# Spline layers of a graph network: the four multiples of a tile's gathered features made by ScalarE as scaled copies, where VectorE made them in one product

## The chip, the cores and the metric

The kernel runs on one core of one Trainium2 chip. The metric is the device time of one execution in microseconds. Three executions of the kernel before gave 17418.46, 17422.82 and 17439.84 us; the median, 17422.82 us, is the time before.

## The reference, cut to what matters

Four residual blocks follow each other on a graph of 12500 nodes with 32 features each and 212500 edges that are sorted by their destination: a tensor product layer, a scatter layer, a neighbour mean, and a block of three spline convolutions. The change touches only the last block. One spline convolution computes this (`W` holds 64 matrices of 32 x 32, and `basis` and `wi` come from the three attributes of an edge):

```python
z = jnp.einsum('nc,kco->nko', x, W)
msg = jnp.zeros((src.shape[0], W.shape[2]), x.dtype)
for s in range(basis.shape[1]):                       # 8 corners of a 4x4x4 grid of knots
    msg = msg + basis[:, s, None] * z[src, wi[:, s]]
agg = jax.ops.segment_sum(msg, dst, num_segments=n)
cnt = jax.ops.segment_sum(jnp.ones((dst.shape[0],), x.dtype), dst, num_segments=n)
agg = agg / jnp.clip(cnt, 1.0)[:, None]
return agg + x @ R + b
```

An edge's weight for knot (k0, k1, k2) is a product of three one-dimensional hat functions. The kernel splits it into 4 values for k0 and 16 values for (k1, k2), and keeps these 20 numbers for each edge in `basis_d`.

## The kernel before, in words

Stages follow one another with a barrier between them. The spline stage (`stage_spline`, called three times) goes over the edges in 208 groups of 1024 edges: 128 partitions times J = 8 tiles. The loop is written out for U = 4 groups, and runs TRIPS = 52 times; one pass over the edges is enough on this data, so each layer has 208 groups and the three layers 624. All engines run the same loop at the same time and are kept in step by counting semaphores; each engine's order is the order of the code.

What one group needs, engine by engine:

- **SP** (L587 and L588) loads the group's 8 x 20 basis values into `bas[b]`, one of four buffers, once the group four back has released it.
- **POOL** (L598 to L606) issues eight indirect DMAs, one per tile, which gather 128 rows of the feature table into `got[b][:, j, :]`, with the row numbers in `idx[b]` (SBUF). It first waits for `indexed` (ScalarE has written the row numbers) and `scaled` (the buffer is free).
- **DVE** makes `place` (L662, which of 16 nodes an edge belongs to). Then, for each tile, it makes `spot` (L670, the product of the 16 basis values and `place`, 128 x 256 elements, both inputs in SBUF), and between the tiles it adds the results of the group two back to the accumulator `agg` (L637, one input in PSUM). Last it waits for all eight gathers and makes `xk` (L675), the four multiples of the features of all eight tiles, in one product of 128 x 1024 elements, with both inputs in SBUF.
- **PE** waits for `scaled` (L708), then for each tile's `spot` (L710), and multiplies `xk` by `spot` into four PSUM banks, two tiles to a bank (L711). After the eighth tile it waits until ScalarE has moved all four banks out (L715), and folds the group with the weights (L694, 16 matmuls in four column groups).
- **ACT** copies each of the four banks to `kept` (L625, 128 x 512) when PE has finished it, and then writes the row numbers for the group three ahead to `idx` (L611, 128 x 8).

So ScalarE may run up to three groups behind POOL (AHEAD = 3 for `idx`, U = 4 for `got` and `bas`), and `xk`, `spot`, `place` and `kept` have two buffers each.

Of the kernel before, what the change touches and what calls it, by code (L numbers as in the profile page):

```python
# [7 lines left out]
ALU = mybir.AluOpType  # L8
# [4 lines left out]
P = 128  # L13
J = 8
# [68 lines left out]
def bc(ap, shape, axis):  # L83
    return ap.unsqueeze(axis).broadcast_to(shape)
# [464 lines left out]
def stage_spline(nc, ctx, tag, table, basis_d, weight, agg, iota_c, idx_all, rel_all, base_all, passes_all):  # L549
# [28 lines left out]
    with nc.Block() as block:  # L578
        @block.sync
        def _(sp):  # L580
            sp.dma_start(wt[:, :, :], weight.rearrange("(k q) c o -> (q c) k o", q=4)).then_inc(weight_loaded, 16)
            with sp.Fori(0, passes_of(sp)) as p:
                with sp.Fori(0, TRIPS) as it:
                    for b in range(U):
                        m = sp.snap((p * TRIPS + it) * U + b + 1)

                        sp.wait_ge(scaled, m)  # L587
                        sp.dma_start(bas[b][:, :, :].rearrange("p j w -> p (j w)"),  # L588
                                     bas_v[bass.ds(it * U + b, 1)].rearrange("a p w -> (a p) w"))\
                          .then_inc(loaded[b], 16)  # L590

        @block.gpsimd
        def _(pool):
            with pool.Fori(0, passes_of(pool)) as p:
                with pool.Fori(0, TRIPS) as it:
                    for b in range(U):
                        m = pool.snap((p * TRIPS + it) * U + b + 1)
                        pool.wait_ge(indexed, m)  # L598

                        pool.wait_ge(scaled, m)  # L600
                        pool.sem_inc(started, 1)
                        for j in range(J):
                            pool.indirect_dma_start(  # L603
                                out=got[b][:, j, :], out_offset=None, in_=table[:, :],
                                in_offset=bass.IndirectOffsetOnAxis(ap=idx[b][:, j:j + 1], axis=0))\
                                .then_inc(gathered[b], 16)  # L606

        @block.scalar
        def _(act):
            def index(slot, group):  # L610
                act.activation(idx[slot][:, :], idx_all[:, bass.ds(group * J, J)], ACT.Copy).then_inc(indexed, 1)  # L611

            for b in range(AHEAD):
                act.activation(idx[b][:, :], idx_all[:, J * b:J * b + J], ACT.Copy).then_inc(indexed, 1)
            act.wait_ge(cleared, 2)
            with act.Fori(0, passes_of(act)) as p:
                with act.Fori(0, TRIPS) as it:
                    for b in range(U):
                        m = act.snap((p * TRIPS + it) * U + b + 1)
                        s = (b + 1) % 2  # L620

                        act.wait_ge(folded, m + 2 * p)
                        for r in range(BANKS):
                            act.wait_ge(crossed, (m - 1) * BANKS + r + 1)
                            act.activation(kept[s][:, :, 2 * r * WT:2 * (r + 1) * WT],  # L625
                                           cross[r][:, :, :, :].rearrange("p k t n -> p k (t n)"), ACT.Copy)\
                               .then_inc(moved_out, 1)

                        index((b + AHEAD) % U, it * U + b + AHEAD)

        @block.vector
        def _(dve):
# [16 lines left out]
            chain.do(dve.tensor_copy(base_sb[:, 2 * J:2 * J + T], base_all[:, :]))  # L649
            chain.do(dve.memset(agg[:, :], 0.0))  # L650
            chain.do(dve.tensor_copy(nodes_row[:, :], iota_c[:, 0:WT]))
            dve.sem_inc(scaled, U)
            dve.sem_inc(added, J)
            with dve.Fori(0, passes_of(dve)) as p:
                with dve.Fori(0, TRIPS) as it:
                    for b in range(U):
                        m = dve.snap((p * TRIPS + it) * U + b + 1)
                        s = (b + 1) % 2
                        first = dve.snap((m + 2 * p) * J)
                        use = dve.snap(p * TRIPS + it + 1)  # L660
                        start = starts(it * U + b)
                        dve.tensor_tensor(place[s][:, :, :], bc(nodes_row[:, :], [P, J, WT], 1),  # L662
                                          bc(rel_all[:, bass.ds((it * U + b) * J, J)], [P, J, WT], 2), ALU.is_equal)\
                           .then_inc(placed, 1)
                        dve.wait_ge(folded, m + 2 * p)
                        add(0, s, first, start[0])
                        dve.wait_ge(loaded[b], use * 16)
                        dve.wait_ge(placed, m)
                        for j in range(J):
                            dve.tensor_tensor(spot[s][:, j, :, :], bc(bas[b][:, j, 4:20], [P, K12, WT], 2),  # L670
                                              bc(place[s][:, j, :], [P, K12, WT], 1), ALU.mult).then_inc(spread, 1)
                            if j + 1 < J:
                                add(j + 1, s, first + (j + 1), start[j + 1])
                        dve.wait_ge(gathered[b], use * (16 * J))
                        dve.tensor_tensor(xk[s][:, :, :, :], bc(got[b][:, :, :], [P, J, 4, C], 2),  # L675
                                          bc(bas[b][:, :, 0:4], [P, J, 4, C], 3), ALU.mult).then_inc(scaled, 1)
                for n in range(2):
                    last = dve.snap(((p + 1) * (NG + 2) - 1 + n) * J)
                    start = starts(NG + n)
                    dve.wait_ge(folded, (p + 1) * (NG + 2) - 1 + n)  # L680
                    for j in range(J):
                        add(j, (n + 1) % 2, last + j, start[j])
                dve.tensor_scalar(nodes_row[:, :], nodes_row[:, :], float(WT), None, ALU.add).then_inc(shifted, 1)
                dve.tensor_scalar(base_sb[:, 2 * J:2 * J + T], base_sb[:, 2 * J:2 * J + T], float(WT), float(DUMP),
                                  ALU.add, ALU.min).then_inc(shifted, 1)
                dve.wait_ge(shifted, 2 * p + 2)

        @block.tensor
        def _(pe):
# [10 lines left out]
            with pe.Fori(0, passes_of(pe)) as p:  # L700
# [3 lines left out]
                with pe.Fori(0, TRIPS) as it:  # L704
                    for b in range(U):
                        m = pe.snap((p * TRIPS + it) * U + b + 1)
                        s = (b + 1) % 2
                        pe.wait_ge(scaled, m + U)  # L708
                        for j in range(J):
                            pe.wait_ge(spread, (m - 1) * J + j + 1)  # L710
                            ins = pe.matmul(cross[j // 2][:, :, j % 2, :], xk[s][:, j, :, :].rearrange("p k c -> p (k c)"),  # L711
                                            spot[s][:, j, :, :].rearrange("p k n -> p (k n)"), start=True, stop=True)
                            if j % 2 == 1:
                                ins.then_inc(crossed, 1)
# [1054 lines left out]
```

## Time and profile before

| what | value |
|---|---|
| time, median of 3 | 17422.82 us |
| the profiled execution's own time | 17424.08 us |
| its span, first to last instruction | 17422.3 us |
| POOL busy, share of the span | 12748.4 us, 73% |
| PE busy, share of the span | 10988.2 us, 63% |
| DVE busy, share of the span | 8519.4 us, 49% |
| ACT busy, share of the span | 2968.6 us, 17% |
| mean granted TensorE clock | 0.762 |
| first and last `xk` product of the spline layers | at 10159.6 and 17289.6 us |

The shares are averages over stages that have different limits. The spline layers are the last 7.3 ms of the span, and the change lies in them alone. Durations in the rows are those of one instruction from its start to its end; where instructions of one engine overlap, the spacing of their starts is smaller than their duration, and the busy time of a group of rows counts the overlap once.

### The profile page before, as it was taken

Reading aid. Unit: us, or ns where it says so; the run is one execution under the profiler, and the core shown is the slowest. Engines: PE = TensorE matmul, PEld = TensorE weight load, DVE = VectorE, ACT = ScalarE, POOL = GpSimd, SP = SyncE. Lnnn points to the kernel's source line nnn. Section 1 sums busy time; section 2 is a strip of 40 time slices with the busy share of each in tenths; the row PEclk is TensorE's granted clock in tenths of the full one; section 3 lists DMA queues with packets and bytes.
Section 4 is the critical chain, followed back from the end, with each engine's and each line's share of the span. In section 5 each row is a group of like instructions: output and inputs, shape, how many; then the busy total and the mean of one; then the engine's idle time right before and its main releaser. Section 6 shows DMA issues by size and latency. Waiting matters only on the chain. (4 is left out here: it accounts for less than half of the span.)

```text
span 17422.3 us, 214876 instructions
## 1 busy us (share of the span) xinstructions
PE 10988.2 (63%) x60319; PEld 8163.9 (47%) x60319; DVE 8519.4 (49%) x19787; ACT 2968.6 (17%) x6472; POOL 12748.4 (73%) x11695
## 2 busy tenths in 40 slices
PE   2888888888677777763333345555555555555555
PEld 1444444444577777762222234444444444444444
DVE  4888888888533333331111144444444444444444
ACT  2222222222100000000000012222122222122221
POOL 2777777777588888876777757777577777577775
PEclk6998999999766666665555578888788888788887
DMA  2111111111122222220000001111011111011110
GB/s 79 17 17 17 17 17 16 17 17 17 29 11 11 11 11 11 11 24 15 14 14 14 14 20 20 19 19 19 17 20 20 19 20 20 17 20 20 19 20 17
DMA packets 1034589, 321.98 MB, mean 18 GB/s; under 512 B 783377, under 2 KB 1028317, under 8 KB 1030653
## 3 DMA queue, kind: packets, MB, share of 16 engines
q0 software_dynamic: 559744, 191.89, 10.1%
q1 hardware_dynamic: 474794, 129.49, 3.3%
q8 instruction: 22, 0.36, 0.0%
q14 instruction: 29, 0.24, 0.0%
HBM read 254.56 MB, written 65.99 MB: 18 GB/s over the span
## 5 line engine op out<-in xcount | busy, mean ns | idle before, releaser
L603 POOL DMA_INDIRECT got_s<-table,idx_s x4992 | 5311.0, 1064 | 1749.6 <-issue 1449.4
L711 PE MATMUL cross_s<-spot_s,xk_s 128*128 128x256 f32 x9984 | 3380.5, 512 | 2310.5 <-DVE xk_s L675 2310.5
L711 PEld LDWEIGHTS cross_s<-spot_s,xk_s 128*128 128x128 f32 x9984 | 2599.1, 267 | 3009.2 <-issue 2475.2
L1227 POOL DMA_INDIRECT sums_d<-sc_acc,sc_row x1664 | 2627.6, 1579 | 542.4 <-issue 542.1
L1047 PE MATMUL p_ys<-p_wo,p_gotT 128*128 128x384 f32 x6656 | 2786.3, 545 | 78.9 <-DVE p_prod L958 78.9
L675 DVE TENSOR_TENSOR xk_s<-got_s,bas_s 128x1024 f32<-128x1024 f32 x624 | 765.7, 1227 | 3740.9 <-DMA got_s<-table,idx_s 3740.9
L625 ACT ACTIVATE kept_s<-cross_s 128x512 f32<-128x512 f32 x2496 | 1490.2, 597 | 5372.6 <-PE cross_s L711 5372.6
L506 POOL DMA_INDIRECT got_n<-table,idx_n x1664 | 1625.4, 977 | 638.0 <-issue 506.8
L670 DVE TENSOR_TENSOR spot_s<-bas_s,place_s 128x256 f32<-128x256 f32 x4992 | 2076.4, 416 | 14.8 <-DMA bas_s<-basis_d 2.0
L848 POOL DMA_INDIRECT p_got<-table,p_idx x1672 | 1583.1, 947 | 536.0 <-issue 508.1
L848 POOL DMA_INDIRECT p_got<-table,p_idt x1672 | 1594.7, 954 | 509.5 <-issue 509.5
L544 PE MATMUL partial_n<-onehot_n,got_n 128*33 128x128 f32 x3328 | 747.4, 417 | 1445.0 <-DMA got_n<-table,idx_n 1445.0
L958 DVE TENSOR_TENSOR p_prod<-p_ys,p_hid 128x768 f32<-128x768 f32 x1664 | 1565.0, 951 | 186.5 <-PE p_ys L1047 183.4
L1047 PEld LDWEIGHTS p_ys<-p_wo,p_gotT 128*128 128x128 f32 x6656 | 1234.9, 206 | 780.4 <-issue 255.0
L965 DVE TENSOR_REDUCE p_outs<-p_prod 128x48 f32<-128x768 f32 x1664 | 1550.9, 942 | 0.0
L544 PEld LDWEIGHTS partial_n<-onehot_n,got_n 128*33 128x33 f32 x3328 | 558.7, 174 | 1633.5 <-issue 1101.9
L694 PE MATMUL out_s<-kept_s,wt_s 128*32 128x128 f32 x20160 | 685.0, 277 | 640.4 <-ACT kept_s L625 494.3
L1330 PE MATMUL sc_totals<-sc_msg,sc_same 128*128 128x32 f32 x3328 | 580.6, 339 | 603.4 <-DVE sc_msg L1296 603.4
L531 DVE TENSOR_TENSOR agg<-agg,partial_n 33x128 f32 x208 | 58.3, 280 | 1827.3 <-PE partial_n L544 1827.3
L694 PEld LDWEIGHTS out_s<-kept_s,wt_s 128*32 128x32 f32 x20160 | 518.8, 110 | 888.9 <-issue 713.5
L1292 DVE TENSOR_TENSOR sc_row<-sc_move,sc_srcf 128x8 int32<-128x8 f32 x208 | 34.8, 167 | 1824.8 <-POOLq L1226 1824.8
L1330 PEld LDWEIGHTS sc_totals<-sc_msg,sc_same 128*128 128x128 f32 x3328 | 554.1, 260 | 642.7 <-DVE sc_msg L1296 642.7
(209 smaller groups left out, 11483.8 us busy)
## 6 DMA issues: line engine op xcount, KB each, us to landing
got_s<-table,idx_s POOLq DMA_INDIRECT x4992
bas_s<-basis_d SPq DMA_DIRECT2D x624, 80.0 KB
p_got<-table,p_idx POOLq DMA_INDIRECT x1672
p_got<-table,p_idt POOLq DMA_INDIRECT x1672
sums_d<-sc_acc,sc_row POOLq DMA_INDIRECT x1664
got_n<-table,idx_n POOLq DMA_INDIRECT x1664
basis_d<-ba_basis SPq DMA_DIRECT2D x13, 1280.0 KB
table<-h SPq DMA_DIRECT2D x6, 1562.5 KB
```

The lines of the kernel that those rows point to most:

```text
L506: pool.indirect_dma_start(out=got[b][:, j, 0:C], out_offset=None, in_=table[:, :], in_offset=bass.IndirectOffsetOnAxis(ap=idx[b][:, j:j + ...
L544: ins = pe.matmul(partial[0:rows, 0:W], got[b][:, j, 0:rows], onehot[b % 2][:, j, :], start=(j == 0), stop=(j == J - 1))
L603: pool.indirect_dma_start(out=got[b][:, j, :], out_offset=None, in_=table[:, :], in_offset=bass.IndirectOffsetOnAxis(ap=idx[b][:, j:j + 1] ...
L625: act.activation(kept[s][:, :, 2 * r * WT:2 * (r + 1) * WT], cross[r][:, :, :, :].rearrange("p k t n -> p k (t n)"), ACT.Copy)\
L670: dve.tensor_tensor(spot[s][:, j, :, :], bc(bas[b][:, j, 4:20], [P, K12, WT], 2), bc(place[s][:, j, :], [P, K12, WT], 1), ALU.mult).then_i ...
L694: ins = pe.matmul(out[s][C * q:C * q + C, 0:J * WT], wt[:, 4 * i + q, :], kept[s][:, 4 * i + q, :], start=(i == 0), stop=(i == K12 // 4 - 1))
L711: ins = pe.matmul(cross[j // 2][:, :, j % 2, :], xk[s][:, j, :, :].rearrange("p k c -> p (k c)"), spot[s][:, j, :, :].rearrange("p k n -> ...
L848: pool.indirect_dma_start(out=got[b][:, j, C * half:C * half + C], out_offset=None, in_=table[:, :], in_offset=bass.IndirectOffsetOnAxis(a ...
L958: dve.tensor_tensor(prod[j % PROD][:, :, :].rearrange("p (a o) h -> p a o h", a=2), ys[j % YR0][:, :, 0:HO * HID] .rearrange("p a (o h) -> ...
L965: dve.tensor_reduce(outs[b % 2][:, j - 1, :], prod[(j - 1) % PROD][:, :, :], AX_X, ALU.add)\
L1047: ins = pe.matmul(ys[j % YR0][:, a, 0:HO * HID], gotT[b % 2][:, j, :], wo[:, HO * a:HO * a + HO, :].rearrange("f o h -> f (o h)"), start=T ...
L1227: pool.indirect_dma_start(out=sums_d[k][:, :], out_offset=bass.IndirectOffsetOnAxis(ap=row[b % 2][:, j:j + 1], axis=0), in_=acc[b % 2][:, ...
```

## The change

VectorE no longer makes `xk`. ScalarE makes it in 32 instructions for each group: for each of the 8 tiles four copies of 128 x 32 elements, each with the edge's basis value as a scale per partition. The copies of the PSUM banks stand between them: banks 0 and 1 are moved after tiles 3 and 5, banks 2 and 3 after tile 7. The semaphore `scaled` now counts tiles instead of groups; the matmul of a tile waits for that tile's `spot` and `xk` alone, the gathers and the load of the basis values wait for all tiles of the group four back, and the load of the basis values also waits for VectorE's `spread`.

```diff
@@ SP
-                        sp.wait_ge(scaled, m)
+                        sp.wait_ge(spread, m * J)
+                        sp.wait_ge(scaled, m * J)
@@ POOL
-                        pool.wait_ge(scaled, m)
+                        pool.wait_ge(scaled, m * J)
@@ ACT
+            def keep(s, r, m):
+                act.wait_ge(crossed, (m - 1) * BANKS + r + 1)
+                act.activation(kept[s][:, :, 2 * r * WT:2 * (r + 1) * WT],
+                               cross[r][:, :, :, :].rearrange("p k t n -> p k (t n)"), ACT.Copy).then_inc(moved_out, 1)
+
                         act.wait_ge(folded, m + 2 * p)
-                        for r in range(BANKS):
-                            act.wait_ge(crossed, (m - 1) * BANKS + r + 1)
-                            act.activation(kept[s][:, :, 2 * r * WT:2 * (r + 1) * WT],
-                                           cross[r][:, :, :, :].rearrange("p k t n -> p k (t n)"), ACT.Copy)\
-                               .then_inc(moved_out, 1)
+                        act.wait_ge(loaded[b], act.snap(p * TRIPS + it + 1) * 16)
+                        act.wait_ge(gathered[b], act.snap(p * TRIPS + it + 1) * (16 * J))
+                        for j in range(J):
+                            for k in range(4):
+                                ins = act.activation(xk[s][:, j, k, :], got[b][:, j, :], ACT.Copy,
+                                                     scale=bas[b][:, j, k:k + 1])
+                            ins.then_inc(scaled, 1)
+                            if j % 2 and j > 1:
+                                keep(s, j // 2 - 1, m)
+                        keep(s, BANKS - 1, m)
 
                         index((b + AHEAD) % U, it * U + b + AHEAD)
@@ DVE
-            dve.sem_inc(scaled, U)
+            dve.sem_inc(scaled, U * J)
+            dve.sem_inc(spread, U * J)
-                        dve.wait_ge(gathered[b], use * (16 * J))
-                        dve.tensor_tensor(xk[s][:, :, :, :], bc(got[b][:, :, :], [P, J, 4, C], 2),
-                                          bc(bas[b][:, :, 0:4], [P, J, 4, C], 3), ALU.mult).then_inc(scaled, 1)
@@ PE
-                        pe.wait_ge(scaled, m + U)
                         for j in range(J):
-                            pe.wait_ge(spread, (m - 1) * J + j + 1)
+                            pe.wait_ge(spread, (m + U - 1) * J + j + 1)
+                            pe.wait_ge(scaled, (m + U - 1) * J + j + 1)
```

ScalarE's instructions of one group before (`kept_s` are the moved banks, `idx_s` the row numbers; ISA and REGISTER_ALU rows are register work for the counts):

```order
L624 ISA
L625 ACTIVATE kept_s<-cross_s 128x16x32
L624 REGISTER_ALU
L625 ACTIVATE kept_s<-cross_s 128x16x32
L624 REGISTER_ALU
L625 ACTIVATE kept_s<-cross_s 128x16x32
L624 REGISTER_ALU
L625 ACTIVATE kept_s<-cross_s 128x16x32
L611 ISA
L611 ACTIVATE idx_s<-idx_all 128x8
```

The same group on ScalarE in the changed kernel (`xk_s` are the multiples; lines from L585 on have moved, the bank copies are now L616 and the row numbers L612):

```order
L629 ISA
L630 REGISTER_ALU
L633 ACTIVATE xk_s<-got_s,bas_s 128x32
L633 ACTIVATE xk_s<-got_s,bas_s 128x32 x15
L615 ISA
L616 ACTIVATE kept_s<-cross_s 128x16x32
L633 ACTIVATE xk_s<-got_s,bas_s 128x32 x8
L615 REGISTER_ALU
L616 ACTIVATE kept_s<-cross_s 128x16x32
L633 ACTIVATE xk_s<-got_s,bas_s 128x32 x8
L615 REGISTER_ALU
L616 ACTIVATE kept_s<-cross_s 128x16x32
```

After these rows come the fourth bank copy and the row numbers. The 32 scaled copies stand ahead of and between the bank copies, sixteen before the first and eight before the second and third.

VectorE's end of a group before (`agg` is the accumulator, `spot_s` the last tile's product):

```order
L637 TENSOR_TENSOR agg<-agg,out_s 128x16
L670 TENSOR_TENSOR spot_s<-bas_s,place_s 128x256
L674 REGISTER_ALU
L675 TENSOR_TENSOR xk_s<-got_s,bas_s 128x1024
```

The same place in the changed kernel, with the load of the next group's window starts:

```order
L648 TENSOR_TENSOR agg<-agg,out_s 128x16
L682 TENSOR_TENSOR spot_s<-bas_s,place_s 128x256
L651 ISA
L651 TENSOR_LOAD base_sb_s
```

VectorE goes from the last `spot` of a group straight to the next group; the product and its wait for the gathers are gone from its order.

## Rows read from the trace of the kernel before

**Rows 1.** Window inside the first layer (stretch, length, busy us and count by engine)

```profile
core 0: us, PE busy (x) PEld busy (x) DVE busy (x) ACT busy (x) POOL busy (x), PEclk, DMA share, GB/s
10400.00:12400.00 2000.00, 1183.22 (x8741) 907.72 (x8742) 895.47 (x3286) 452.25 (x910) 1555.65 (x1459) 0.81 0.10 19
```

**Rows 2.** Groups by line, whole span (busy us, mean ns | idle before, what ended it)

```profile
L603 POOL DMA_INDIRECT got_s<-table,idx_s x4992 | 5311.0, 1064 | 1749.6 <-issue 1449.4 <-DVEq L652 229.2 <-ACT idx_s L611 71.0
L675 DVE TENSOR_TENSOR xk_s<-got_s,bas_s 128x1024 f32<-128x1024 f32 x624 | 765.7, 1227 | 3740.9 <-DMA got_s<-table,idx_s 3740.9
L625 ACT ACTIVATE kept_s<-cross_s 128x512 f32<-128x512 f32 x2496 | 1490.2, 597 | 5372.6 <-PE cross_s L711 5372.6
```

**Rows 3.** The gathers' own durations (ns, min/median/max)

```profile
L603 POOL DMA_INDIRECT got_s<-table,idx_s x4992: 940/944/1996, 10148.5 to 17285.6; - x200
```

**Rows 4.** Timeline of all engines from 14000 us (start, duration; idle before)

```profile
14003.34 1.22 DVE L675 TENSOR_TENSOR xk_s<-got_s,bas_s 128x1024 f32<-128x1024 f32 x1 [6.00 <-DMA got_s<-table,idx_s]
14003.54 1.84 POOL L603 DMA_INDIRECT got_s<-table,idx_s  x1 [0.30 <-issue]
...
14004.70 3.72 PE L711 MATMUL cross_s<-spot_s,xk_s 128*128 128x256 f32 x16 [2.30 <-DVE xk_s L675]
...
14005.86 0.60 ACT L625 ACTIVATE kept_s<-cross_s 128x512 f32<-128x512 f32 x1 [4.65 <-PE cross_s L711]
...
14008.45 0.60 ACT L625 ACTIVATE kept_s<-cross_s 128x512 f32<-128x512 f32 x1 [0.27 <-PE cross_s L711]
14008.95 0.20 ACT L611 ACTIVATE idx_s<-idx_all 128x8 int32 x1
...
14009.19 1.08 PE L694 MATMUL out_s<-kept_s,wt_s 128*32 128x128 f32 x32 [0.78 <-ACT kept_s L625]
...
14014.25 1.22 DVE L675 TENSOR_TENSOR xk_s<-got_s,bas_s 128x1024 f32<-128x1024 f32 x1 [6.02 <-DMA got_s<-table,idx_s]
14014.44 1.86 POOL L603 DMA_INDIRECT got_s<-table,idx_s  x1 [0.30 <-issue]
...
14015.61 6.02 PE L711 MATMUL cross_s<-spot_s,xk_s 128*128 128x256 f32 x16 [5.33 <-DVE xk_s L675]
...
14025.06 1.22 DVE L675 TENSOR_TENSOR xk_s<-got_s,bas_s 128x1024 f32<-128x1024 f32 x1 [5.93 <-DMA got_s<-table,idx_s]
14025.34 1.76 POOL L603 DMA_INDIRECT got_s<-table,idx_s  x1 [0.30 <-issue]
...
14027.31 0.42 DVE L670 TENSOR_TENSOR spot_s<-bas_s,place_s 128x256 f32<-128x256 f32 x1
14027.41 1.14 POOL L603 DMA_INDIRECT got_s<-table,idx_s  x1 [0.31 <-issue]
```

**Rows 5.** Timeline at the first layer's start

```profile
10147.85 3.64 PE L694 MATMUL out_s<-kept_s,wt_s 128*32 128x128 f32 x64 [61.98 <-DVEq L653]
...
10158.52 0.94 POOL L603 DMA_INDIRECT got_s<-table,idx_s  x1 [0.30 <-issue]
10159.57 1.23 DVE L675 TENSOR_TENSOR xk_s<-got_s,bas_s 128x1024 f32<-128x1024 f32 x1 [4.67 <-DMA got_s<-table,idx_s]
10159.77 1.85 POOL L603 DMA_INDIRECT got_s<-table,idx_s  x1 [0.30 <-issue]
...
10164.75 0.60 ACT L625 ACTIVATE kept_s<-cross_s 128x512 f32<-128x512 f32 x1 [1.11 <-PE cross_s L711]
```

**Rows 6.** ScalarE's groups by shape; L867 and L873 take one operand per partition

```profile
L867 ACT ACTIVATE p_dist<-p_nodes_row,p_rel 128x128 f32<-128x128 f32 x1664 | 506.1, 386 | 0.6
L873 ACT ACTIVATE p_onehot<-p_dist,p_one 128x1024 f32<-128x1024 f32 x208 | 238.8, 1148 | 25.1
L614 ACT ACTIVATE idx_s<-idx_all 128x8 int32<-128x8 int32 x9 | 1.2, 197 | 65.7 <-PEq L1702 65.7
```

**Rows 7.** ScalarE's timeline in the tensor product stage

```profile
1020.30 0.31 ACT L905 ACTIVATE p_act<-p_outs 128x128 f32<-128x128 f32 x1 [1.46 <-DVE p_outs L965]
1020.52 2.43 ACT L867 ACTIVATE p_dist<-p_nodes_row,p_rel 128x128 f32<-128x128 f32 x8
```

## The prediction, made before the changed kernel ran

> **What bounds the kernel now.** I read the windows first, then the groups by line, then the timeline. In a window inside the first layer [rows 1] POOL is busy for 1555.65 of 2000 us with 1459 instructions, and no other engine reaches 60%. The groups by line say what the remaining quarter is [rows 2]: before 4992 gathers POOL sat idle for 1749.6 us, of which 229.2 us belong to the layers' starts and the rest, some 0.30 us before each gather, is put down to the issue or to ScalarE's row numbers that came in the same 0.30 us. So inside a layer POOL waits for nobody: it issues gathers back to back, and the others wait for it. VectorE waits 3740.9 us for the gathers before `xk`, 6.0 us per group [rows 2]. One group costs POOL 8 x (1.064 + 0.305) = 10.95 us (mean gather, plus the gap before it), and 624 groups make 6834 us.
>
> The median gather takes 944 ns, but the longest 1996 ns, and the mean is 1064 ns [rows 2, 3]. The excess over the median is 4992 x (1.064 - 0.944) = 599 us. The timeline shows where it sits [rows 4]: one gather in a group is long, the one that is issued 0.2 us after VectorE's `xk` product has begun. The product at 14003.34 ends at 14004.56, and the gather ends at 14005.38; the next pair ends at 14015.47 and 14016.30, the third at 14026.28 and 14027.10, and the layer's first pair at 10160.80 and 10161.62 [rows 4, 5]. The gather's end is each time 0.82 or 0.83 us behind the product's end, however early it began. An undisturbed gather takes 0.94 us, so POOL stops about 0.12 us into the gather, stands until the product is over, and then does the remaining 0.82 us. The gather that started before the product, at 10158.52, took 0.94 us [rows 5]. A shorter product of the same sort does the same: the `spot` at 14027.31 ends at 14027.73, and the gather beside it, 1.14 us long, ends 0.82 us later [rows 4].
>
> The stall recurs because the two are tied: the product waits for the eighth gather of its group to land, some 1.4 us after POOL has issued it, and by then POOL has started the second gather of the next group.
>
> **What the change removes.** The product at L675 goes from VectorE, 624 times 1.227 us [rows 2]. VectorE's time by itself is worth nothing, since it waits 6 us per group; what counts is the stall of POOL. The four long gathers named take 1.84, 1.86, 1.76 and 1.85 us, 1.83 on average, which is 0.88 us over the median; 624 of them make 549 us. The bound from above is the whole excess of 599 us; the 50 us between hold small hits by `spot` like the 0.20 us of the one at 14027.41, and long gathers that began a little earlier. I take 560 us as removed and leave 39 us for the small hits, which the change does not take away.
>
> Will POOL hit `spot` more often? After the change VectorE no longer starts its eight `spot` products at a fixed distance from a gather, so their place against POOL can shift. A hit costs at most the 0.42 us of a `spot` less the 0.12 us before POOL reads, 0.30 us. A hit also sets POOL just behind a `spot`, and three pairs of `spot` and `agg` (0.42 us each) last about as long as a gather and its gap (1.25 us), so one hit per group is the most I count: 0 to 187 us in all, against 39 us now. I keep 39 us, since the rows show no reason for the phase to get worse.
>
> The Trainium skill (SBUF — State Buffer, the section on which ops grab the shared pair) says that a product with two SBUF inputs contends with GpSimd's reads, but also that such products were not seen to stall DMAs issued by GpSimd, because writing descriptors needs the other interface. By the second half the stall would have another cause and nothing would be gained; it is the second rival below. The gathers here do read SBUF for their row numbers, so the first half fits the 0.82 us.
>
> **What the change adds.** ScalarE gets 32 copies of 128 x 32 per group. No copy with a scale per partition is in the trace; the nearest are the 128 x 128 ones at L867, which take a bias per partition: 386 ns each, but eight in a row are busy for 2.43 us, so they start (2.43 - 0.386) / 7 = 0.292 us apart and overlap by 0.09 us [rows 6, 7]. From L867 to L873 896 elements more cost 1148 - 386 = 762 ns, 0.85 ns each [rows 6]. For 96 elements fewer I take off 0.08 us: 0.30 us each, starts 0.21 us apart. From below, the three 128 x 8 copies without such an operand (1.2 us for nine, 197 ns each) start 0.10 us apart [rows 6]; from above, no overlap would make it 0.30 us. I take 0.21, the value of the row with the same operand and the same back-to-back order.
>
> Per group: 32 x 0.21 = 6.7 us; four bank copies at 0.50 us (a copy at 14008.45, the next instruction at 14008.95), 2.0 us; the row numbers, 0.1 us [rows 4]. That is 8.8 us. Then the wait for the last bank: PE may begin the eighth tile only after its four copies. `xk` ended at 14004.56 and PE began 0.14 us later; the first bank was moved 1.16 us after that, for two tiles [rows 4]. Two tiles take 0.87 us where PE is fast (0.60 + 0.27, rows 4) and 1.71 us where it is slow (0.60 + 1.11, rows 5). So PE needs 0.44 or 0.86 us for the last tile and about 0.3 us until ScalarE sees it: 0.88 or 1.30 us, of which the third bank copy hides 0.50. The stall is 0.4 to 0.8 us. ScalarE's group is then 9.2 to 9.6 us, with up to 0.3 us more for the register work and three waits at its head, of which no row tells.
>
> PE itself: eight tiles cost 3.5 to 6.9 us, the fold 1.08 (14009.19) to 1.82 us (half of the 3.64 us for two folds in rows 5), the way from the last tile over the bank copy to the fold 0.3 + 0.60 + 0.2 us: 5.7 to 9.8 us. The copies of the next group run beside the fold.
>
> POOL without the long stall: 8 x (0.944 + 0.305) = 9.99 us, with the small hits 10.05 us. ScalarE at 9.2 to 9.9 and PE at up to 9.8 us stay below it, narrowly, and ScalarE may lag by three groups before POOL has to wait for its row numbers, so single late groups cost nothing. VectorE is left with some 4 us per group. The new waits (SP for `spread`, PE per tile) fall on counts that are reached earlier; POOL's extra register instruction per group lies in the gap of 0.30 us, or adds under 0.1 us.
>
> **The end of a layer.** The last group's tail is not hidden. From the start of `xk` to the end of the last bank copy it took 5.7 us with the fast PE (14003.34 to 14009.05, rows 4) and up to 3.4 us more if all four banks come at the slow spacing, 9.1 us; ScalarE now needs 9.2 to 9.9 us from the same moment. I count 2 us per layer, 6 us for three.
>
> **Sum.** 17424 us (the profiled execution, 1.3 us over the median) - 560 + 6 = 16870 us.
>
> **Rivals.**
> A. ScalarE, or its ring with PE, becomes the bound. If the copies start 0.235 us apart instead of 0.21 with the slow PE, ScalarE's group passes POOL's 10.05 us. For it: the margin is 0.2 to 0.8 us and one term has no row. Against it: the overlap in 1664 instructions of L867. At 10.5 us the time is 17424 - (10.95 - 10.5) x 624 + 6 = 17150 us.
> B. The long gather has another cause, and the stall stays or moves with the landing. The time is then 17424 + 6 = 17430 us, no change. Against it: ends 0.82 us behind the product to within 0.01 us, and the same tie at a `spot`.
> C. Slower: scaled copies do not overlap, since each reads a new scale from SBUF. Then 32 x 0.305 = 9.8 us, and with 2.5 us for the rest ScalarE needs 12.3 us: 17424 + (12.3 - 10.95) x 624 = 18270 us. It decides from a spacing of (10.95 - 2.5) / 32 = 0.264 us on. Against it: L867 also takes a new operand each time, and starts 0.09 us before its predecessor's end. The Trainium skill (ScalarE: Activation LUTs, Rules for kernel authors) says to multiply on VectorE, not ScalarE, as ScalarE is the slower one per element; here ScalarE was busy for only 452 of 2000 us [rows 1], so the rule decides only if rival C holds.
> D. `spot` hits POOL in every group: 16870 + 150 = 17020 us.
>
> **Chances.** Forecast 0.70, A 0.14, B 0.05, C 0.06, D 0.05. The best case that the rows give is all of the 599 us off without a longer tail, 16825 us; below it I leave 25 us for the spread between executions. The range of 16800 to 17130 us holds the forecast, D and the milder half of A. Differences under 0.2% (35 us) can't be told from no change here. Faster is the forecast, A and D, 0.89; same is B, 0.05; slower is C, 0.06.
>
> **What would show it.** Gathers with a longest of about 1.25 us and a mean near 0.95 us; POOL idle only for its 0.30 us gaps; a group every 10.0 to 10.1 us; scaled copies of about 0.30 us with busy time of 0.21 us each; ScalarE busy for over 85% of a window; PE waiting for ScalarE inside a group. Wrong would be gathers of 1.8 us still there (B), or POOL waiting for `idx` or `scaled` (A, C).

## The result and the profile after

The changed kernel took 16886.01 us (median of four runs, 16879.60 to 16890.93) against 17427.12 us (median of four) for the kernel before: ratio 0.9689, 95% interval 0.9672 to 0.9706. The forecast was 16870 us. The profiled execution of the changed kernel took 16890.93 us, 533 us less than that of before; its span is 16889.2 us.

The groups by line of the changed kernel that answer to [rows 2] (busy us, mean ns | idle before):

```profile
L604 POOL DMA_INDIRECT got_s<-table,idx_s x4992 | 4771.5, 956 | 1749.3 <-issue 1480.8
L633 ACT ACTIVATE xk_s<-got_s,bas_s 128x32 f32<-128x32 f32 x19968 | 4422.0, 309 | 485.8 <-DMA got_s<-table,idx_s 482.2
L720 PE MATMUL cross_s<-spot_s,xk_s 128*128 128x256 f32 x9984 | 3454.2, 438 | 1589.9 <-ACT xk_s L633 1320.2
L616 ACT ACTIVATE kept_s<-cross_s 128x512 f32<-128x512 f32 x2496 | 1453.7, 582 | 266.8 <-PE cross_s L720 265.7
```

The mean gather fell from 1064 to 956 ns, and POOL's busy time on gathers by 5311.0 - 4771.5 = 539.5 us. POOL's idle time before gathers is the same as before to 0.3 us. That is the whole gain: 533 us is 539.5 less some 6 us. ScalarE now waits for gathers, 482.2 us in all, so POOL still sets the pace. The gathers' own durations, answering to [rows 3]:

```profile
L604 POOL DMA_INDIRECT got_s<-table,idx_s x4992: 940/944/1210, 10151.2 to 16752.8; - x200
```

No gather is over 1.21 us. The window inside the first layer, answering to [rows 1], with the waits of that window (total us, times, longest). The layer's last gather ends at 12250.57 us, so the last 49 us of this window lie behind it:

```profile
10400.00:12300.00 1900.00, 1285.19 (x8992) 686.64 (x8992) 698.14 (x3136) 1668.12 (x6828) 1403.73 (x1468) 0.93 0.11 21
```

```profile
DVE agg L648 <- PE out_s L703: 1106.0, 185, 9.8
...
POOL got_s L604 <- issue: 432.8, 1420, 0.3
PE cross_s L720 <- ACT xk_s L633: 360.5, 949, 2.6
...
ACT xk_s L633 <- DMA got_s<-table,idx_s: 115.2, 166, 2.7
```

ScalarE is busy for 88% of the window where it was 23%, and still waits for gathers in 166 of some 184 groups. One group costs POOL 8 x (0.956 + 0.305) = 10.09 us where it was 10.95 us. The timeline of three groups (start, duration; idle before):

```profile
14000.12 0.94 POOL L604 DMA_INDIRECT got_s<-table,idx_s  x1 [0.30 <-issue]
14000.17 3.50 ACT L633 ACTIVATE xk_s<-got_s,bas_s 128x32 f32<-128x32 f32 x16 [0.80 <-DMA got_s<-table,idx_s]
...
14001.33 0.42 DVE L682 TENSOR_TENSOR spot_s<-bas_s,place_s 128x256 f32<-128x256 f32 x1
14001.37 1.20 POOL L604 DMA_INDIRECT got_s<-table,idx_s  x1 [0.30 <-issue]
...
14004.05 1.79 ACT L633 ACTIVATE xk_s<-got_s,bas_s 128x32 f32<-128x32 f32 x8
...
14008.86 0.60 ACT L616 ACTIVATE kept_s<-cross_s 128x512 f32<-128x512 f32 x1 [0.37 <-PE cross_s L720]
14009.36 0.20 ACT L612 ACTIVATE idx_s<-idx_all 128x8 int32 x1
...
14010.35 3.50 ACT L633 ACTIVATE xk_s<-got_s,bas_s 128x32 f32<-128x32 f32 x16 [0.80 <-DMA got_s<-table,idx_s]
...
14020.53 1.59 ACT L633 ACTIVATE xk_s<-got_s,bas_s 128x32 f32<-128x32 f32 x7 [0.79 <-DMA got_s<-table,idx_s]
```

ScalarE needs 9.39 us from its first copy to the end of the row numbers (14000.17 to 14009.56), which is also the median of the 624 groups, and then stands 0.80 us until the next group has landed. Sixteen copies take 3.50 us: (3.50 - 0.31) / 15 = 0.213 us apart. The one gather that is still long, 1.20 us, ends at 14002.57, 0.82 us behind the `spot` that ends at 14001.75.

### The profile page after: what moved, and what is told of

Read it like the earlier page. It is cut to its first block and busy times, and to the rows that moved or that the text cites. A ratio compares the mean times of both kernels' runs of the same rounds, so it can differ in the third digit from the quotient of the medians.

```text
span 16889.2 us, 240463 instructions
## 1 busy us (share of the span) xinstructions
PE 11156.9 (66%) x60319; PEld 7257.1 (43%) x60319; DVE 7813.6 (46%) x19163; ACT 7054.0 (42%) x26440; POOL 12215.8 (72%) x11695
## 5 line engine op out<-in xcount | busy, mean ns | idle before, releaser
L604 POOL DMA_INDIRECT got_s<-table,idx_s x4992 | 4771.5, 956 | 1749.3 <-issue 1480.8
L633 ACT ACTIVATE xk_s<-got_s,bas_s 128x32 f32<-128x32 f32 x19968 | 4422.0, 309 | 485.8 <-DMA got_s<-table,idx_s 482.2
L720 PE MATMUL cross_s<-spot_s,xk_s 128*128 128x256 f32 x9984 | 3454.2, 438 | 1589.9 <-ACT xk_s L633 1320.2
L720 PEld LDWEIGHTS cross_s<-spot_s,xk_s 128*128 128x128 f32 x9984 | 1622.3, 201 | 3347.3 <-issue 1778.0
L648 DVE TENSOR_TENSOR agg<-agg,out_s 128x16 f32 x5040 | 836.6, 166 | 3745.2 <-PE out_s L703 3738.6
L616 ACT ACTIVATE kept_s<-cross_s 128x512 f32<-128x512 f32 x2496 | 1453.7, 582 | 266.8 <-PE cross_s L720 265.7
L1252 ACT ACTIVATE sc_acc<-sc_totals 128x256 f32<-128x256 f32 x208 | 79.7, 383 | 3091.1 <-PE sc_totals L1339 3091.1
L703 PE MATMUL out_s<-kept_s,wt_s 128*32 128x128 f32 x20160 | 804.6, 309 | 640.5 <-ACT kept_s L616 494.2
L890 ACT ACTIVATE p_gotT<-p_turned 128x512 f32<-128x512 f32 x418 | 249.6, 597 | 1936.6 <-PE p_turned L1013 1932.0
L703 PEld LDWEIGHTS out_s<-kept_s,wt_s 128*32 128x32 f32 x20160 | 603.6, 122 | 908.4 <-issue 756.0
```

What stands on the lines that cost most here:

```text
L604: pool.indirect_dma_start(out=got[b][:, j, :], out_offset=None, in_=table[:, :], in_offset=bass.IndirectOffsetOnAxis(ap=idx[b][:, j:j + 1] ...
L616: act.activation(kept[s][:, :, 2 * r * WT:2 * (r + 1) * WT], cross[r][:, :, :, :].rearrange("p k t n -> p k (t n)"), ACT.Copy).then_inc(mo ...
L633: ins = act.activation(xk[s][:, j, k, :], got[b][:, j, :], ACT.Copy, scale=bas[b][:, j, k:k + 1])
L703: ins = pe.matmul(out[s][C * q:C * q + C, 0:J * WT], wt[:, 4 * i + q, :], kept[s][:, 4 * i + q, :], start=(i == 0), stop=(i == K12 // 4 - 1))
```

## The experiments

The kernel before ran again beside each set of these runs, with medians of 17397 to 17411 us; ratios are against those. The changed kernel ran again in experiment 6 (16894.85 us), and differences to it are against that run.

**1. Put the product back, beside the change.**

```diff
# the changed kernel, VectorE, after the eight spot products (xd is read by nobody)
+                        dve.wait_ge(gathered[b], use * (16 * J))
+                        dve.tensor_tensor(xd[s][:, :, :, :], bc(got[b][:, :, :], [P, J, 4, C], 2),
+                                          bc(bas[b][:, :, 0:4], [P, J, 4, C], 3), ALU.mult).then_inc(again, 1)
# SP and POOL, before they reuse bas and got
+                        sp.wait_ge(again, m)
+                        pool.wait_ge(again, m)
```

> The changed kernel, and VectorE makes its old product of 128 x 1024 again, with the old wait for the gathers, into a tile that nobody reads; gathers and basis loads also wait for it. Theory (a product with two SBUF inputs holds up the gather beside it until it ends): the second gather of each group is about 1.85 us again, 0.9 us over 0.944, 550 to 600 us of excess in all, a group every 10.95 us, and the time is back at 17400 to 17450 us, although ScalarE still makes the copies that are used. Rival (the gain came from PE and ScalarE working tile by tile): the time stays at 16890 us within 35 us.

17187.74 us: ratio 0.9877 (0.9861 to 0.9894) to the kernel before, about halfway. The excess of the gathers over 0.944 us is 4992 x (1.018 - 0.944) = 369 us, 310 us more than with the change alone, and the time is 293 us over that of the changed kernel (16894.85 us in experiment 6). So excess and time go together, but only 315 of 624 groups have the long gather. The trace of this run shows which:

```profile
16006.60 0.94 POOL L608 DMA_INDIRECT got_s<-table,idx_s  x1 [0.30 <-issue]
16006.73 1.23 DVE L692 TENSOR_TENSOR xd_s<-got_s,bas_s 128x1024 f32<-128x1024 f32 x1 [5.41 <-DMA got_s<-table,idx_s]
...
16016.54 1.23 DVE L692 TENSOR_TENSOR xd_s<-got_s,bas_s 128x1024 f32<-128x1024 f32 x1 [4.90 <-DMA got_s<-table,idx_s]
16016.59 1.99 POOL L608 DMA_INDIRECT got_s<-table,idx_s  x1 [0.30 <-issue]
```

A gather that starts 0.13 us ahead of the product is not held; one that starts 0.05 us behind the product's start is held until 16018.58, 0.81 us behind its end. Counted over the run: of 229 second gathers that began before the product none was long; of 303 that began 0.05 us or more behind it all but two were, and those two belong to the next layer, behind its barrier. Between the two it is the product that waits:

```profile
16038.82 1.29 DVE L692 TENSOR_TENSOR xd_s<-got_s,bas_s 128x1024 f32<-128x1024 f32 x1 [6.17 <-DMA got_s<-table,idx_s]
16038.86 0.94 POOL L608 DMA_INDIRECT got_s<-table,idx_s  x1 [0.30 <-issue]
```

116 second gathers began between 0.020 us ahead of the product's start and 0.044 us behind it. None took over 0.953 us, and all their products took 1.235 to 1.301 us in place of 1.225. The product starts later than it did, a median of 1.51 us behind the eighth gather's end against 1.40 us before the change, and so the second gather, which starts 1.55 us behind it, often slips by. The time lies outside both expectations, and neither theory had foreseen half; experiments 7 to 9 take this up.

**2. The same product with one input in PSUM.**

```diff
+    flat_ps = m_.ps("flat_ps" + tag, [P, 512])        # 32 ones
-                                          bc(bas[b][:, :, 0:4], [P, J, 4, C], 3), ALU.mult).then_inc(again, 1)
+                                          bc(flat_ps[:, 0:J * 4].rearrange("p (j k) -> p j k", k=4), [P, J, 4, C], 3), ALU.mult).then_inc(again, 1)
```

> As the run before, with the same wait and size, but the product's second input is a constant in PSUM, so that VectorE reads one input in SBUF alone. Theory: no gather is held up by it; excess of all gathers over 0.944 us under 100 us, 16890 us within 50 us. Rival (any long VectorE instruction beside a gather, or the landing itself, holds it up): 17430 us as with the SBUF input.

16895.46 us, ratio 0.9712 (0.9696 to 0.9728): no loss against the changed kernel. From its groups by line:

```profile
L609 POOL DMA_INDIRECT got_s<-table,idx_s x4992 | 4762.1, 954 | 1750.5 <-issue 1465.0 <-DVEq L671 230.0 <-ACT idx_s L617 44.2
L694 DVE TENSOR_TENSOR xd_s<-got_s,flat_ps_s 128x1024 f32<-128x1024 f32 x624 | 761.9, 1221 | 3163.7 <-DMA got_s<-table,idx_s 3163.7
```

The instruction is as long (1221 ns) and comes at the same event, but the mean gather stays at 954 ns. It starts a median of 1.61 us behind the eighth gather's end, later than in experiment 1, so most second gathers began ahead of it and would have slipped by in any case. But 117 began 0.05 us or more behind its start, and none of them took over 0.953 us. Neither VectorE's length nor the landing holds POOL; the second SBUF input does.

**3. The product in eight pieces, in the kernel before.**

```diff
-                        dve.tensor_tensor(xk[s][:, :, :, :], bc(got[b][:, :, :], [P, J, 4, C], 2),
-                                          bc(bas[b][:, :, 0:4], [P, J, 4, C], 3), ALU.mult).then_inc(scaled, 1)
+                        for j in range(J):
+                            ins = dve.tensor_tensor(xk[s][:, j, :, :], bc(got[b][:, j, :], [P, 4, C], 1),
+                                                    bc(bas[b][:, j, 0:4], [P, 4, C], 2), ALU.mult)
+                        ins.then_inc(scaled, 1)
```

> The kernel before, with VectorE's product cut into eight products of 128 x 128, one behind the other. Theory: a gather is held up only until the end of the piece that it meets, at most 0.28 - 0.12 us, perhaps twice per group: excess 50 to 200 us in place of 599 us, time 16880 to 17030 us. Rival (POOL can't get in between products that follow each other without a gap): the stall grows to the length of all eight, some 2 us per group, 17900 to 18200 us.

17071.68 us, ratio 0.9810 (0.9794 to 0.9827), 42 us over the theory's range; excess 239 us, also over it. POOL does get in between the pieces, so the rival falls, but not everywhere:

```profile
14013.48 1.71 DVE L676 TENSOR_TENSOR xk_s<-got_s,bas_s 128x128 f32<-128x128 f32 x8 [4.80 <-DMA got_s<-table,idx_s]
14013.55 1.04 POOL L603 DMA_INDIRECT got_s<-table,idx_s  x1 [0.30 <-issue]
14014.90 1.31 POOL L603 DMA_INDIRECT got_s<-table,idx_s  x1 [0.30 <-issue]
14015.11 0.29 DVE L662 TENSOR_TENSOR place_s<-nodes_row_s,rel_all 128x128 f32<-128x128 f32 x1
```

The gather at 14013.55 lost only 0.10 us, so it got in between two pieces. The one at 14014.90 ends at 14016.21, 0.81 us behind the end of `place` at 14015.40. It lost 0.37 us, more than the 0.29 us of `place`, and began 0.21 us ahead of `place`, which alone would not have held it by the count in experiment 1. So it met a piece of `xk` first and did not get in between that and `place`. 417 gathers end so, 152 of the 239 us.

**4. How much room ScalarE has.**

```diff
+                        for k in range(4):
+                            act.activation(xd[s][:, k, :], got[b][:, 0, :], ACT.Copy, scale=bas[b][:, 0, k:k + 1])
```

> The changed kernel with four more scaled copies per group on ScalarE, into a tile that nobody reads. A group took ScalarE 9.39 us and POOL 10.08 us; four copies 0.212 us apart add 0.85 us. Theory: ScalarE becomes the bound at 10.24 to 10.30 us per group: 16890 + 0.2 x 624 = 16990 to 17030 us, and POOL waits for ScalarE. Rival (ScalarE has more room than its busy time shows, as its copies overlap with waits): 16890 us within 35 us.

16990.75 us, ratio 0.9766 (0.9750 to 0.9782), 96 us over the changed kernel. The new copies and POOL in its groups by line:

```profile
L605 POOL DMA_INDIRECT got_s<-table,idx_s x4992 | 4773.6, 956 | 1821.0 <-issue 1559.5 <-DVEq L666 228.8 <-ACT idx_s L613 32.7
L633 ACT ACTIVATE xd_s<-got_s,bas_s 128x32 f32<-128x32 f32 x2496 | 591.6, 309 | 110.1 <-DMA got_s<-table,idx_s 92.1
```

ScalarE's wait for gathers falls from 482 to 92 us, and these 92 us are the waits at the three layers' starts, some 31 us each: inside the layers it waits for no gather any more. POOL's idle time rises by 72 us. So ScalarE bounds this kernel; the change left it about 0.7 us of room per group, and four copies use it up.

**5. The product stays on VectorE, its factors in PSUM.** The kernel before with one more small copy on ScalarE and the waits that go with it:

```diff
+                        act.activation(fac[s][:, 0:J * 4].rearrange("p (j k) -> p j k", k=4), bas[b][:, :, 0:4], ACT.Copy)\
+                           .then_inc(factored, 1)
-                                          bc(bas[b][:, :, 0:4], [P, J, 4, C], 3), ALU.mult).then_inc(scaled, 1)
+                                          bc(fac[s][:, 0:J * 4].rearrange("p (j k) -> p j k", k=4), [P, J, 4, C], 3), ALU.mult).then_inc(scaled, 1)
```

> The kernel before, in which ScalarE copies the 32 factors of a group (128 x 32) to PSUM, and VectorE's product of 128 x 1024 reads them there. Nothing else moves: VectorE still makes all multiples in one product, with the old wait. Theory (two SBUF inputs hold up the gather): no gather is held up by the product, the hits by `spot` stay at about 36 us, and the time is 540 to 580 us under the kernel before beside it, as with the change. Rival (the change won because the work went to ScalarE and PE is fed by tile): the time stays at that of the kernel before, within 40 us.

16861.76 us (16859.12 to 16865.96), ratio 0.9691 (0.9678 to 0.9704), 539 us under the kernel before, 1 us short of the expected range, and 33 us under the changed one. The excess over 0.944 us is 34 us where the changed kernel has 59. The whole gain is had with VectorE's product in place.

```profile
L605 POOL DMA_INDIRECT got_s<-table,idx_s x4992 | 4746.2, 951 | 1749.5 <-issue 1403.6 <-DVEq L657 229.2 <-ACT idx_s L613 116.7
L681 DVE TENSOR_TENSOR xk_s<-got_s,fac_s 128x1024 f32<-128x1024 f32 x624 | 762.1, 1221 | 3183.5 <-DMA got_s<-table,idx_s 3183.5
```

The product and the second gather lie beside each other as in the kernel before:

```profile
14005.11 1.22 DVE L681 TENSOR_TENSOR xk_s<-got_s,fac_s 128x1024 f32<-128x1024 f32 x1 [5.22 <-DMA got_s<-table,idx_s]
14005.16 0.94 POOL L605 DMA_INDIRECT got_s<-table,idx_s  x1 [0.30 <-issue]
...
14015.09 1.22 DVE L681 TENSOR_TENSOR xk_s<-got_s,fac_s 128x1024 f32<-128x1024 f32 x1 [4.80 <-DMA got_s<-table,idx_s]
14015.21 0.94 POOL L605 DMA_INDIRECT got_s<-table,idx_s  x1 [0.30 <-issue]
```

535 second gathers began 0.05 us or more behind the product's start, and none took over 0.956 us. In the kernel before 594 began so, and all 594 were long. So the gathers did not slip by, as half of them did in experiment 1; nothing held them.

**6. No product with two SBUF inputs left.** In the changed kernel, `place` and the node numbers in PSUM:

```diff
-    place = [m_.sb(f"place{b}" + tag, [P, J, WT]) for b in range(2)]
-    nodes_row = m_.sb("nodes_row" + tag, [P, WT])
+    side = [m_.ps(f"side{b}" + tag, [P, 4 * J, WT]) for b in range(2)]
+    place = [t[:, 0:J, :] for t in side]
+    nodes_row = side[0][:, J, :]
```

> The changed kernel with `place` and the row of node numbers in PSUM, so that neither `spot` nor `place` has two inputs in SBUF. Theory: the rest of the excess, 59 us, goes to under 10 us; 40 to 60 us under the changed kernel, if VectorE's products are not slowed by reading PSUM beyond what PE and POOL leave room for. Rival (the remaining long gathers are put down to VectorE wrongly): no difference beyond 20 us.

The same in the kernel before, with the factors copied to `side` by VectorE (`dve.tensor_copy(fac[s], bas[b][:, :, 0:4])`, and `fac[s]` as the product's second input):

> The kernel before with factors, `place` and node numbers in PSUM, all copied there by VectorE itself, ScalarE as before. Theory: no VectorE instruction of the loop has two inputs in SBUF, all gathers take 0.944 us, a group 9.99 us; 590 to 620 us under the kernel before beside it, and 40 to 60 us under the changed kernel, with a tail as short as before. Rival: as the changed kernel or slower, because VectorE or PE in bursts now sets the pace.

And the changed kernel beside them:

> The changed kernel once more, to stand beside the three others on the same chip: 0.969 of the kernel before beside it, 530 to 550 us less.

16830.62 us (16829.82 to 16834.63; ratio 0.9674, 0.9660 to 0.9687) for the first, 16822.38 us (16821.73 to 16833.54; ratio 0.9670, 0.9657 to 0.9683) for the second, and 16894.85 us (16890.17 to 16897.97; ratio 0.9710, 0.9697 to 0.9723) for the changed kernel: 64 and 72 us under the change, a little more than expected. Against the kernel before beside them the second is 579 us less and the changed kernel 506 us less, short of the 590 to 620 and the 530 to 550 us expected: in this set the kernel before took 17400.90 us, 26 us less than in the result above. Why it was faster there stays open. The gathers of the first and of the second:

```profile
L605 POOL DMA_INDIRECT got_s<-table,idx_s x4992: 940/944/962, 10151.0 to 16692.4; - x200
```

```profile
L606 POOL DMA_INDIRECT got_s<-table,idx_s x4992: 940/944/961, 10156.9 to 16695.7; - x200
```

No gather is long any more. Both beat both kernels. The ranges of their times overlap, so they can't be told apart by time, but the second does it with ScalarE as free as it was before: 463 of 1900 us busy in a window where the changed kernel has 1668.

```profile
10400.00:12300.00 1900.00, 1195.28 (x9077) 928.04 (x9077) 907.22 (x3524) 462.91 (x930) 1386.33 (x1471) 0.83 0.12 21
```

**7. The unused product, twice as long** (`xd` of 128 x 2048, eight basis values per edge).

> The changed kernel with VectorE's unused product again, as in the first of these runs, but twice as long (128 x 2048, both inputs in SBUF, 2.3 us). In the first run only 315 of 624 groups had a long gather: the product held every second gather of a group that began 0.05 us or more behind the product's start, and none that began before it. Theory (a gather is held when it comes to its read while the product runs, until the product's end): where the second gather slips by, the third, 1.25 us later, falls into the longer product and is held for about 1.0 us; every group loses 1.0 to 2.2 us, the excess is 700 to 1300 us, the time 17600 to 18200 us. Rival (half of the products do not hold POOL for a reason that lies in the product, so doubling it doubles the loss of that half alone): excess near 650 us and half of the groups without a gather over 1.25 us.

18021.34 us, ratio 1.0352 (1.0334 to 1.0369); excess 4992 x (1.182 - 0.944) = 1188 us, and 621 of 624 groups have a gather over 1.25 us.

```profile
14004.29 2.29 DVE L692 TENSOR_TENSOR xd_s<-got_s,bas_s 128x2048 f32<-128x2048 f32 x1 [6.10 <-DMA got_s<-table,idx_s]
14004.39 3.01 POOL L608 DMA_INDIRECT got_s<-table,idx_s  x1 [0.30 <-issue]
```

The product ends at 14006.58 and the gather at 14007.40, again 0.82 us later. 551 of the held gathers are the second of their group and 70 the third: those that slip by are held one gather later.

**8. The basis load elsewhere, first try.**

```diff
-                        sp.wait_ge(spread, m * J)
+                        sp.wait_ge(spread, (m + 1) * J)
```

> The first of these runs again (the unused product of 128 x 1024 beside the changed kernel), with the load of the basis values issued later: it waits for one more group of `spot`, which moves it from beside the last gather of a group to the middle of the next one. Theory (the load's packets beside the last gather's delay the landing by 0.1 us, so that half of the second gathers are past their read when the product starts): the product starts 0.1 us earlier, nearly every group has its long gather, the excess is 550 to 620 us and the time 17380 to 17450 us. Rival (something else sets the phase): the excess stays at 370 us and the time at 17190 us within 40 us.

17250.22 us, ratio 0.9903 (0.9886 to 0.9920), excess 424 us. The edit didn't do what it was for: the load was still issued 6.7 gathers into a group (median), as in experiment 1. The time lies between the two expectations and outside both, and it says nothing of the theory.

**9. The basis load elsewhere, with a wait that holds it,** and experiment 1 again beside it.

```diff
-                        sp.wait_ge(spread, m * J)
+                        sp.wait_ge(spread, (m + 2) * J)
```

> The run before this set asked for a later load of the basis values, but its wait was already met: the load stayed beside the last two gathers of a group. Here the load waits for `spot` of one group more, which puts it in the middle of a group. Theory as then: away from the last gather, the product starts about 1.4 us behind that gather, the second gather of nearly every group falls 0.05 us or more behind the product's start and is held; over 500 long gathers, excess 500 to 620 us, time 17330 to 17450 us. Rival (the load does not set the phase): 300 to 400 long gathers and 17150 to 17270 us, as the unused product with the load where it was.

> The unused product of 128 x 1024 beside the changed kernel once more, on the chip of the run above: 300 to 400 long gathers, 17150 to 17270 us.

17411.26 us with the load moved, ratio 1.0004 to the kernel before (0.9994 to 1.0013), and 17197.26 us, ratio 0.9881 (0.9864 to 0.9897), without. The load is now issued 4.3 gathers into a group, the product starts 1.45 us behind the eighth gather instead of 1.52, and 520 gathers are long instead of 284, which is 16 fewer than the 300 expected. With the load moved, two products and the gathers beside them:

```profile
14000.70 1.23 DVE L692 TENSOR_TENSOR xd_s<-got_s,bas_s 128x1024 f32<-128x1024 f32 x1 [5.12 <-DMA got_s<-table,idx_s]
14000.86 1.89 POOL L608 DMA_INDIRECT got_s<-table,idx_s  x1 [0.30 <-issue]
...
14011.73 1.22 DVE L692 TENSOR_TENSOR xd_s<-got_s,bas_s 128x1024 f32<-128x1024 f32 x1 [6.15 <-DMA got_s<-table,idx_s]
14011.79 1.98 POOL L608 DMA_INDIRECT got_s<-table,idx_s  x1 [0.30 <-issue]
```

So every other part of the change together is worth nothing that these runs can tell: with ScalarE making all the copies, PE fed by tile, and the product running beside them unused, the kernel is as slow as before. And the load's place in the group decides how many gathers are caught.

## Why the prediction was right

- **What bounds it.** POOL's gathers, before and after: its idle time in the gaps did not change, and the time followed the gathers' excess in every run in which POOL set the pace.
- **What the change removes.** Forecast 560 us, measured 5311.0 - 4771.5 = 539.5 us. The long gathers beside `xk` are gone to the last one. The term that was mis-sized is the rest: the small hits, kept at 39 us, are 4992 x (0.956 - 0.944) = 60 us. 404 gathers over 0.98 us now end some 0.82 us behind a `spot` or `place`, against 195 before; experiment 6 shows that they are held by these products, as with `place` in PSUM none is left. VectorE no longer starts its group at a fixed distance from a landing but when PE has folded (1106.0 us of waiting in the window above). That this is why more gathers are hit is argued; no run moved VectorE's start alone. The prediction saw no reason for the phase to get worse. These 20 us are what the profiled gain of 533 us fell short of the forecast's 554 us. Rival D, one such hit in every group, gave 150 us more and did not come.
- **The mechanism.** Experiments 2 and 5 show it from one side (same length, same event, one input in PSUM: no stall), 1, 7 and 9 from the other (the product back: the stall is back, and with a product twice as long it lasts about twice as long). Rival B, another cause of the long gather, falls with experiments 2 and 5, where the product still waits for the same landing and holds nothing. What in the gather collides with the product, its reading of the row numbers or something else, was not tried. One reading of the prediction does not hold: that POOL stops 0.12 us into the gather. A gather that starts up to 0.12 us ahead of a product would then be held too; in experiment 1, 141 second gathers began so, and none was. The 0.82 us is what a gather still needs once it is let go; it does not tell when it is caught. The sum does not rest on this, as it took the length of the long gathers from rows; rival D's 0.30 us a hit does, and the longest hit after the change is 1.210 - 0.944 = 0.27 us.
  The Trainium skill (SBUF — State Buffer, Who interferes with whom) has both halves of what was weighed. That a product with two SBUF inputs contends with GpSimd's reads agrees with these runs. That such products were not seen to stall DMAs issued by GpSimd does not hold for these gathers, which lost 0.9 us each.
- **ScalarE.** Forecast: 0.30 us per copy, 0.21 us apart, 9.2 to 9.9 us per group; measured 0.309, 0.213 and 9.39 us. The 128 x 128 copies with a bias per partition were the right neighbour: an operand per partition did not keep copies from overlapping, so rival C did not come. The wait for the last bank, forecast at 0.4 to 0.8 us, is 0.37 us in the rows shown and at the median of the 624 groups.
- **Room.** The margin of 0.2 to 0.8 us to rival A was about 0.7 us by experiment 4: with 0.85 us more ScalarE became the bound.
- **The end of a layer.** 6 us were forecast, and 539.5 - 533 leaves 6 us. From a layer's last gather to the next layer's first it is 2.1 and 1.9 us longer; behind the third layer it is not longer, and the rest is in the first microseconds ahead of the layers.

That the work moved to ScalarE was thus not what paid. The Trainium skill (ScalarE: Activation LUTs, Rules for kernel authors) has products on VectorE, which it calls the faster one per element. The traces agree on the speed: the multiples of a group take ScalarE 32 x 0.213 = 6.8 us and VectorE 1.23 us. But the rule did not decide the time here: with `place` in PSUM, 16822 us with `xk` on VectorE and 16831 us with it on ScalarE can't be told apart.

## What to carry to other kernels

When one engine sets the pace and some of its instructions are longer than the median, look for the instruction of another engine whose end they follow at a fixed distance, before counting work. Here the cure is not to move the work but to take one input out of SBUF: one copy of 128 x 32 values per group to PSUM gave as much as 32 scaled copies on ScalarE. An experiment that puts the suspect back, unused, tells contention from work.

## What the runs showed of the hardware that was not expected

- The hold goes both ways, by who comes first. In the six traces with a product of 128 x 1024 or 128 x 2048 that has both inputs in SBUF (the kernel before, experiments 1, 7 and 8, both runs of 9), no second gather of the same layer that began up to 0.044 us behind the product's start was held, and every one from 0.046 us on was. The gathers just short of that make the product wait, for at most 0.08 us (1.301 in place of 1.225 us, experiment 1), while a product keeps a gather to its own end. With one input in PSUM neither waits: the products take 1.220 to 1.223 us wherever the gather lies (experiments 2 and 5).
- So a product that started 0.07 us earlier made the kernel 214 us slower (the two runs of experiment 9).
- Products that follow each other without a gap can hold one gather for more than one of them (0.37 us over a piece of `xk` and `place` in experiment 3), while between other pieces gathers got through. Why there and not elsewhere was not tried.
- The granted TensorE clock inside a layer was 0.81 [rows 1] where PE got a whole group at once, 0.93 when ScalarE fed it tile by tile, and 0.83 with the product back on VectorE (experiment 6), as shares of the upper of its two levels, 2.4 GHz (the windows of the last two reach some 50 to 70 us past the layer's last gather); the mean `cross` matmul went from 512 ns (the profile before) to 438 ns. Before, PE stood idle for 5.33 and 2.30 us ahead of a group's matmuls [rows 4]; after, it waits for ScalarE 949 times in a window for 360.5 us, 0.38 us each. That the even feed is what raised the clock was not tried by itself. It was worth nothing here, as PE did not bound.
- Where the load of the basis values is issued 1.6 to 5.8 gathers into a group (the kernel before, experiments 5 and 7, and 9 with the load moved), the product starts a median of 1.40 to 1.45 us behind the eighth gather's end. Where it is issued 6.7 to 7.5 gathers in (experiments 1, 2 and 8, and 9 without the move), it starts 1.48 to 1.61 us behind. This fits the expectation that the load delays the landing beside it. In the trace of experiment 9 with the load moved, which has the landings of 312 groups, the fifth gather, beside which the load is issued, lands a median of 1.51 us behind its end, and the seven others 1.42 to 1.44 us. Why a load does so was not tried.
